# Two-layer recurrent block on eight cores: head loads with the dimension outermost, values projected four tiles to a bank, tables between every two row scores, distance rows loaded one head at a time

## The chip, the cores and the metric

The program runs on the 8 cores of one Trainium2 chip. Each core holds one of two batch entries (1024 positions of width 128) and owns a quarter of its positions at the end; every core runs the same instruction streams, and no core waits for another. The metric is the device time of the slowest core in microseconds. Engines are named as in the profile: PE is TensorE, PEld its weight loads, DVE VectorE, ACT ScalarE, POOL GpSimd, SP the engine that issues nearly all DMAs.

## The reference, cut to what matters

The change lies in the first of the two layers, in its two attentions of 16 heads of width 8: a causal one inside the gate (`c`), and one with relative positions as the mixer (`r`).

```python
# mixer (r): scores and context with embeddings by clipped distance
rel_idx = jnp.clip(pos[None, :] - pos[:, None], -32, 32) + 32
scores = jnp.einsum('bihd,bjhd->bhij', Q, K) * inv_sqrt_dk
scores = scores + jnp.einsum('bihd,ijd->bhij', Q, rel_k_emb[rel_idx]) * inv_sqrt_dk
attn = jax.nn.softmax(scores, axis=-1)
ctx = jnp.einsum('bhij,bjhd->bihd', attn, V) + jnp.einsum('bhij,ijd->bihd', attn, rel_v_emb[rel_idx])
# gate (c): causal attention, then a mixture of experts
att = jnp.where(causal, jnp.einsum('bhqd,bhkd->bhqk', q, k) / jnp.sqrt(8.), -jnp.inf)
y = jnp.einsum('bhqk,bhkd->bhqd', jax.nn.softmax(att, axis=-1), v)
```

After it come the experts of the gate, a linear attention, a feed-forward block and low-rank adapters; the change does not touch them.

## The kernel before, in words

`stage_attention` runs 32 heads one after the other: ten causal heads (0 to 9), the sixteen relative ones (10 to 25), six causal ones (26 to 31). Queries and keys are cut into three bf16 pieces that add up to the f32 value, so that a head's product of width 8 becomes one product over 48 rows of pieces, in both operands: three query pieces beside key piece 0, two beside piece 1, one beside piece 2.

**Start.** DVE, ACT and PE normalize x, turn it (`xnT`, `h1T`, kept as rows of `h_probs`), project queries and keys of the causal heads (`job` of kind "proj", L1168) and cut them in pieces. SP loads head 0 out of the pieces in SBUF (`load_first_head`, L268, six DMAs of 8 rows for the queries and six for the keys), stores all pieces in HBM (L574), waits for that, and loads heads 1 and 2 from there (`load_head`, L255 and L257). Meanwhile PE makes eight tables, one for each tile of 128 positions t: four products of 260 columns (L1172), which ACT copies to `by_distance` (L810). The four banks `h_b_ps` take them in turn, and `kept` says which copy a job has to wait for. Right behind each table PE projects the values of both attentions for that tile into `h_o_ps` (L1182, L1183), and ACT copies these (L816). Between the tables PE works ahead with row scores (`score_piece`, L1053, a causal mask L1056): 12 of head 0 and 8 of head 1. `TABLES_FIRST` tables come first, then one behind every `PIECES_PER_TABLE` row scores. DVE takes each row score's maximum (L882) out of three banks `h_a_ps`.

**A head's maximum.** Once all row scores of a head are in, DVE makes the negative maxima in three bf16 pieces, PE turns them (`turn_max`, L1065), DVE copies them (L935), and SP writes them by DMA as 3 further rows of `q` (`maxima`, L541). PE waits for that DMA (`max_in`) before its first transposed score of the head (L1080 in a causal head, L1098 in a relative one). ACT exponentiates (L855), and PE sums with the values (L1148).

**SP during head n** goes through: a wait for the sums of head n-1 and the loads of head n+3 (six DMAs in a causal head, nine in a relative one, of 24, 16 and 8 rows of 2 KB); a window store; `maxima(n+1)`; at n = 1, 3, 5 a store of pieces (L551); at n below 4 two stores of tables (L596); then the rows by distance of the heads that `REL_AT` names (L285, 768 KB a head). From n = 27 on it loads rows back by distance (L319). SP works in order, so a maximum waits behind the loads issued ahead of it.

**POOL** copies each table's last column (L714), then adds biases to values (`prepare`, L629), cuts the relative arrays (L311 to L314) and fills the rows by distance beyond the window (`fill`, L297 to L305, one head in each of heads 5 to 8 at first). DVE needs a filled head only at its first row score, in the head two before (L896).

## Time and profile before

| | |
|---|---|
| three runs | 639.53, 642.61 and 646.82 us; median 642.61 |
| the profiled execution | 641.12 us, of which 639.4 is the span of its slowest core (core 2) |
| spans of its eight cores | 627.8 to 639.4 us |
| busy share of the span on core 2 | PE 92%, DVE 77%, ACT 68%, PEld 57%, POOL 40% |
| granted TensorE clock, mean over the span | 0.978 on core 2, 0.980 to 0.992 on the others |

The profile is one execution, on core 2 where no other is named. Times are us from the first instruction. A row of the timeline gives start, duration, engine, line, operation and count, and in brackets how long the engine was idle just before and what ended that. SPq is the time that SP's queue takes to issue a DMA, not the transfer. A row of windows gives a stretch's length, the busy time of each engine with its count of instructions, the granted TensorE clock (1.00 is 2.4 GHz, 0.50 is 1.2 GHz), the mean busy share of the core's 16 DMA engines, and GB/s.

### The profile page before, as it was taken

How to read it: one execution, taken by the hardware profiler on the slowest of the kernel's cores; microseconds unless marked ns; L12 is line 12 of the kernel's file. 1: busy time of each engine (PE TensorE's matmuls, PEld its weight loads, DVE VectorE, ACT ScalarE, POOL GpSimd, SP SyncE). 2: the span in 40 equal slices, each digit the busy share in tenths (PEclk: the TensorE clock that was granted, in tenths of full speed). 3: DMA queues.
4: the chain of work that ended last, by engine and by line, in shares of the span. 5: the costliest groups of instructions: out<-in, count | busy, mean ns of one | idle time of the engine just before them, and what ended most of it. 6: DMA issues, size and time to landing. Idle time of an engine off the chain costs nothing. (4 is left out here: it accounts for less than half of the span.)

```text
span 639.4 us, 14711 instructions; the slowest of 8 cores (627.8 to 639.4 us)
## 1 busy us (share of the span) xinstructions
PE 589.0 (92%) x5522; PEld 365.3 (57%) x5522; DVE 492.1 (77%) x1508; ACT 432.7 (68%) x732; POOL 253.2 (40%) x259
## 2 busy tenths in 40 slices
PE   5889999899999999999999998988998999889996
PEld 2455555444555555555555554556776777468794
DVE  6368887698888887888887577658689999877663
ACT  4756555346777777777777875646978788566623
POOL 4115459820565566766650002243119634110000
PEclk9879999799999999999999999889999999989999
DMA  4212574200334434443332325651092311000000
GB/s 139 87 62 84 207 233 143 62 28 20 119 120 133 152 130 151 143 124 118 120 122 69 114 68 125 123 123 34 3 305 97 109 56 34 1 2 1 1 2 10
DMA packets 65926, 60.26 MB, mean 94 GB/s; under 512 B 19976, under 2 KB 55583, under 8 KB 65727
## 3 DMA queue, kind: packets, MB, share of 16 engines
q1 hardware_dynamic: 65855, 59.32, 30.8%
q8 instruction: 44, 0.72, 0.5%
q14 instruction: 27, 0.22, 0.1%
HBM read 37.40 MB, written 21.46 MB: 92 GB/s over the span
## 5 line engine op out<-in xcount | busy, mean ns | idle before, releaser
L855 ACT ACTIVATE h_probs<-h_b_ps 128x1024 f32<-128x1024 f32 (+7 forms) x256 | 210.9, 838 | 116.1 <-PE h_b_ps L1082 63.7
L902 DVE TENSOR_REDUCE h_part_max<-h_a_ps 128x1 f32<-128x512 f32 (+4 forms) x320 | 151.3, 499 | 15.6 <-PE h_a_ps L1053 15.6
L1053 PE MATMUL h_a_ps<-ks,q 96*128 96x512 bf16 (+3 forms) x544 | 145.5, 331 | 9.5 <-DVE h_part_max L902 7.3
L882 DVE TENSOR_REDUCE h_part_max<-h_a_ps 128x1 f32<-128x512 f32 (+1 forms) x192 | 101.0, 553 | 44.1 <-PE h_a_ps L1056 25.0
L1148 PE MATMUL h_o_ps<-h_probs,vs 128*32 128x256 f32 (+7 forms) x1280 | 113.2, 314 | 0.3
L1053 PEld LDWEIGHTS h_a_ps<-ks,q 96*128 96x128 bf16 x544 | 49.7, 99 | 61.5 <-DVE h_part_max L902 28.6
L1091 PE MATMUL h_b_ps<-q,ks 99*128 99x128 bf16 (+2 forms) x448 | 80.0, 289 | 0.0
L896 DVE CUSTOM_DVE_ANT_0 h_near<-h_a_ps,rel_rows 128x160 f32<-128x160 f32 (+2 forms) x160 | 48.5, 303 | 23.1 <-PE h_a_ps L1053 23.1
L1080 PE MATMUL h_b_ps<-q,ks 99*128 99x512 bf16 (+1 forms) x192 | 54.4, 342 | 8.4 <-DMA q<-h_neg_maxT 7.5
L1642 DVE TENSOR_TENSOR e_mid_pair<-e_mid,e_mid_pair 128x512 fp32r<-128x512 f32 x64 | 55.6, 913 | 6.0 <-ACT e_mid_pair L1527 5.4
L1091 PEld LDWEIGHTS h_b_ps<-q,ks 99*128 99x128 bf16 x448 | 37.1, 100 | 38.3 <-issue 25.9
L1148 PEld LDWEIGHTS h_o_ps<-h_probs,vs 128*32 128x32 f32 x1280 | 46.8, 111 | 21.1 <-ACT h_probs L855 7.9
L758 ACT ACTIVATE h_win<-h_near,h_neg_terms 128x192 f32<-128x192 f32 (+1 forms) x128 | 56.5, 442 | 0.0
L629 POOL TENSOR_TENSOR vs<-results,rows 128x64 f32<-128x64 f32 x32 | 10.1, 320 | 108.2 <-PE h_o_ps L1148 107.9
L1524 ACT ACTIVATE e_mid<-e_bank,cols 128x512 f32<-128x512 f32 x64 | 43.8, 684 | 12.2 <-PE e_bank L1823 8.9
L1842 PE MATMUL e_bank<-e_mid_pair,e_w_pair 128*128 128x512 f32 x192 | 48.1, 399 | 3.8 <-POOL e_w_pair L1451 2.1
L1148 PE MATMUL h_o_ps<-h_probs,x 128*32 128x256 f32 x384 | 51.5, 382 | 0.0
L1148 PE MATMUL h_o_ps<-h_probs,mixer 128*32 128x256 f32 x384 | 51.3, 383 | 0.0
L1823 PE MATMUL e_bank<-e_h2T_pair,e_w_pair 128*128 128x512 f32 x192 | 47.2, 393 | 0.2 <-ACT e_mid L1524 0.2
L1842 PEld LDWEIGHTS e_bank<-e_mid_pair,e_w_pair 128*128 128x128 f32 x192 | 35.4, 188 | 14.7 <-DVE e_mid_pair L1642 3.2
L1527 ACT CAST e_mid_pair<-e_mid 128x512 fp32r<-128x512 f32 x64 | 39.8, 621 | 2.1
L1823 PEld LDWEIGHTS e_bank<-e_h2T_pair,e_w_pair 128*128 128x128 f32 x192 | 35.7, 188 | 9.0 <-issue 0.8
(349 smaller groups left out, 1063.0 us busy)
## 6 DMA issues: line engine op xcount, KB each, us to landing
rel_rows<-rel SPq DMA_DIRECT2D x16, 768.0 KB, 5.4
window<-h_win SPq DMA_DIRECT2D x16, 768.0 KB, 5.7
rel<-by_distance SPq DMA_DIRECT2D x8, 520.0 KB, 5.4
e_w<-in_exp_w SPq DMA_DIRECT2D x16, 256.0 KB, 4.0
by_distance<-gates SPq DMA_DIRECT2D x8, 512.0 KB, 4.2
by_distance<-window SPq DMA_DIRECT2D x8, 504.0 KB, 5.7
by_distance<-in_mats SPq DMA_DIRECT2D x1, 2647.5 KB, 14.1
split<-h_win SPq DMA_DIRECT2D x3, 768.0 KB, 4.4
```

What stands on the lines that cost most here:

```text
L758: nc.scalar.activation(win_sb[head % 2][:, i, w0:w1], near[:, head % NEAR_RING, i, w0:w1], ACT.Exp, bias=neg_terms[:, n % NEAR_RING, i, 0: ...
L855: nc.scalar.activation(probs[:, j, lo:S], b_ps[j % 2][:, lo:S], ACT.Exp).then_inc(exp_done, 1)
L882: last = nc.vector.tensor_reduce(parts[:, hf:hf + 1], ps[:, 0:hi - lo], AX.X, ALU.max)
L896: last = nc.vector.tensor_tensor_reduce(near[:, head % NEAR_RING, i, w:w + end - first], ps[:, first - lo:end - lo], rel[:, n % RING, i, w ...
L902: last = nc.vector.tensor_reduce(parts[:, part:part + 1], ps[:, a - lo:b - lo], AX.X, ALU.max)
L1053: last = nc.tensor.matmul(ps[:, a - lo:b - lo], lhs, ks[0:AROWS, u, kind, a:b], start=(m == 0), stop=False, skip_group_check=True)
L1080: nc.tensor.matmul(ps[:, a:b], ks[0:SROWS, u, 0, j * P:(j + 1) * P], q[0:SROWS, u, a:b], start=True, stop=False, skip_group_check=True)
L1091: last = nc.tensor.matmul(b_ps[j % 2][:, a:b], ks[0:SROWS, u, kind, j * P:(j + 1) * P], q[0:SROWS, u, a:b], start=not own, stop=False, ski ...
L1148: last = nc.tensor.matmul(out, slots[:, n % RING, j, :], weights, start=(j == 0), stop=(j == NS - 1), skip_group_check=True)
L1642: nc.vector.tensor_tensor(mid_pair[:, unit % 2, 1, k, :], mid[:, k, :], mid_pair[:, unit % 2, 0, k, :].bitcast(F32), ALU.subtract).then_in ...
L1823: last = nc.tensor.matmul(bank[k][:, :], w1_pair[:, e % 2, i, k * P:(k + 1) * P], h2T_pair[:, j, c * BANK:(c + 1) * BANK], start=(m == 0), ...
L1842: last = nc.tensor.matmul(bank[4 + unit % 4][:, :], w2_pair[:, e % 2, i, k * D:(k + 1) * D], mid_pair[:, unit % 2, j, k, :], start=(k == 0 ...
```

## The change

Five edits, all in the attention stage.

1. `load_head` and `load_first_head` write a head's rows in another order: dimension outermost, copies of a piece inside (row d x copies + i instead of i x 8 + d), in queries and keys alike. `load_first_head` so needs three DMAs for queries and three for keys instead of six and six.
2. The values are projected by four more jobs in the ring of `h_b_ps`: four tiles of one attention to a bank (`VALUES_AFTER`), copied by ACT in one piece. `o_ps`, `v_projected` and `v_kept` are no longer used for them.
3. One table comes first instead of two, and then one behind every two row scores instead of every three.
4. Rows by distance of relative heads 0 to 3: one head's at n = 4, 5, 6 and 7, instead of two at n = 4 and two at n = 6.
5. ACT keeps the first half of `xnT` one copy earlier; POOL prepares the values of heads 0 to 2 ahead of the tables' last columns.

```diff
 def load_head(sp, G, M, n):
...
     def rows(array, piece, step, count):
         return bass.AP(M.split.tensor, (array * PIECES + piece) * piece_size + head_of(n) * (DK * S),
-                       [[step, count], [S, DK], [1, S]])
+                       [[S, DK], [step, count], [1, S]])
...
 def load_first_head(sp, G, pieces, a):
     for piece in range(PIECES):
-        r = (0, 3 * DK, 5 * DK)[piece]
-        for i in range(PIECES - piece):
-            rows = slice(r + i * DK, r + (i + 1) * DK)
-            out, source = (G.ks[rows, 0, 0, :], piece) if a else (G.q[rows, 0, :], i)
-            sp.dma_start(out, pieces[0:DK, a, source, :]).then_inc(G.loaded[0], 16)
+        reps = PIECES - piece
+        if a:
+            out, source = G.ks[piece_rows(piece), 0, 0, :], pieces[0:DK, a, piece, :].unsqueeze(1).to_broadcast(
+                [DK, reps, S])
+        else:
+            out, source = G.q[piece_rows(piece), 0, :], pieces[0:DK, a, 0:reps, :]
+        sp.dma_start(out, source).then_inc(G.loaded[0], 16)
...
-    TABLES_FIRST = 2
-    PIECES_PER_TABLE = 3
+    TABLES_FIRST = 1
+    PIECES_PER_TABLE = 2
+    VALUES_AFTER = {0: ("c_v", 0), 1: ("c_v", 1), 5: ("r_v", 0), 6: ("r_v", 1)}
...
-    REL_AT = {4: (0, 1), 6: (2, 3)}
+    REL_AT = {4: (0,), 5: (1,), 6: (2,), 7: (3,)}
...
-            pool.wait_ge(v_kept, NT)
+            pool.wait_ge(*values_kept("c_v"))
             for n in range(3):
                 prepare(n)
+            for t in range(NT):
+                pool.wait_ge(*table_kept(t))
+                nc.gpsimd.tensor_copy(G.rel_last[:, :, t], G.rel_sb[:, t, :, NREL - 1]).then_inc(slot_ready, 1)
...
+                if kind == "v":
+                    name, quad = c
+                    values = G.v_causal if name == "c_v" else G.v_rel
+                    nc.scalar.copy(values[:, :, quad * QUAD:(quad + 1) * QUAD, :].rearrange("p h t d -> p t h d"),
+                                   ps[:, :].rearrange("p (t h d) -> p t h d", t=QUAD, d=DK)).then_inc(proj_kept, 1)
...
             first_piece(3)
+            keep_normalized(0)
             second_piece(2)
-            keep_normalized(0)
             second_piece(3)
...
+                if kind == "v":
+                    name, quad = c
+                    src = h1T if name == "c_v" else xnT
+                    for k in range(QUAD):
+                        t = quad * QUAD + k
+                        last = nc.tensor.matmul(ps[:, k * P:(k + 1) * P], src[:, t * P:(t + 1) * P], G.mat(name),
+                                                start=True, stop=True)
+                    last.then_inc(projected, 1)
```

On PE, from the first table on (L1172 are tables, L1182 and L1183 values, L1053 with the mask L1056 row scores of head 0), the program before has:

```order
L1172 MATMUL h_b_ps<-h_near,rel_rows 128x260 x4
L1182 MATMUL h_o_ps<-mats,h_probs 128x128
L1183 MATMUL h_o_ps<-mats,h_probs 128x128
L1172 MATMUL h_b_ps<-h_near,rel_rows 128x260 x4
L1182 MATMUL h_o_ps<-mats,h_probs 128x128
L1183 MATMUL h_o_ps<-mats,h_probs 128x128
L1053 MATMUL h_a_ps<-ks,q 128x128
L1056 MATMUL h_a_ps<-mask_ij,identb 128x128
L1053 MATMUL h_a_ps<-ks,q 128x256
```

The same place in the changed program, where tables are L1192, values L1183, row scores L1065 with the mask L1068:

```order
L1192 MATMUL h_b_ps<-h_near,rel_rows 128x260 x4
L1183 MATMUL h_b_ps<-mats,h_probs 128x128 x4
L1065 MATMUL h_a_ps<-ks,q 128x128
L1068 MATMUL h_a_ps<-mask_ij,identb 128x128
L1065 MATMUL h_a_ps<-ks,q 128x256
L1068 MATMUL h_a_ps<-mask_ij,identb 128x128
L1192 MATMUL h_b_ps<-h_near,rel_rows 128x260 x4
L1183 MATMUL h_b_ps<-mats,h_probs 128x128 x4
```

The row scores of head 0 begin one table earlier, the values stand in the tables' banks, and the first row score of head 1 stands behind seven tables and all values, where it stood behind six tables with theirs.

On SP, from the maximum at n = 4 (L541) to that at n = 6, with the rows by distance (L285), the program before has (the first six DMAs between are the loads of head 8, the next six those of head 9):

```order
L541 DMA q<-h_neg_maxT 3x8x128
L285 DMA rel_rows<-rel 128x8x192 x2
...
L541 DMA q<-h_neg_maxT 3x8x128
L551 DMA split<-h_win 128x3x1024
...
L541 DMA q<-h_neg_maxT 3x8x128
L285 DMA rel_rows<-rel 128x8x192 x2
```

The changed program, with the maximum at L557 and the rows by distance at L288:

```order
L557 DMA q<-h_neg_maxT 3x8x128
L288 DMA rel_rows<-rel 128x8x192
...
L557 DMA q<-h_neg_maxT 3x8x128
L567 DMA split<-h_win 128x3x1024
L288 DMA rel_rows<-rel 128x8x192
...
L557 DMA q<-h_neg_maxT 3x8x128
L288 DMA rel_rows<-rel 128x8x192
```

One row load instead of two now stands between a maximum and the next head's loads at n = 4 and n = 6; a second one follows at n = 5 (behind the store of pieces) and at n = 7.

## Rows read from the trace of the kernel before

**Rows 1.** The page's first line, and windows of heads 0 to 8 and 9 to 24.

```profile
span 639.4 us, 14711 instructions; the slowest of 8 cores (627.8 to 639.4 us)
...
46.80:130.00 83.20, 77.83 (x923) 42.39 (x921) 66.51 (x202) 45.53 (x77) 57.26 (x56) 0.95 0.44 142
130.00:346.00 216.00, 207.22 (x2295) 111.47 (x2288) 181.69 (x736) 159.30 (x250) 113.57 (x104) 1.00 0.36 113
```

**Rows 2.** Waits of all engines: who waited for whom, us, times, longest.

```profile
PE h_b_ps L1080 <- DMA q<-h_neg_maxT: 7.5, 6, 2.9
```

**Rows 3.** Timeline of the start: SP, DVE, and the row score that waits.

```profile
19.65 4.09 SPq L268 DMA_DIRECT2D q<-h_probs  x6
...
20.13 1.51 DVE L995 TENSOR_TENSOR h_probs<-h_probs 128x512 bf16<-128x512 f32 x2
...
27.86 0.97 SPq L574 DMA_DIRECT2D split<-h_probs  x2
...
33.85 0.76 SPq L255 DMA_DIRECT2D q<-split  x1
...
37.20 0.29 SPq L257 DMA_DIRECT2D ks<-split  x1
...
40.00 0.23 PE L1053 MATMUL h_a_ps<-ks,q 96*128 96x128 bf16 x1 [1.98 <-DMA ks<-split]
```

**Rows 4.** Windows of the table stretch ahead of that wait and behind it.

```profile
28.80:38.00 9.20, 9.20 (x81) 5.87 (x80) 5.92 (x12) 6.94 (x24) 0.95 (x5) 1.00 0.53 189
...
41.40:48.00 6.60, 6.60 (x29) 3.82 (x30) 2.73 (x7) 3.04 (x10) 1.62 (x7) 0.50 0.13 41
```

**Rows 5.** Timeline where the heads begin, and from a maximum's copy to its head.

```profile
42.41 0.28 PE L1065 MATMUL h_a_ps<-identb,h_neg_max 128*24 128x128 bf16 x1
...
46.86 1.06 PE L1080 MATMUL h_b_ps<-q,ks 99*128 99x512 bf16 x2
...
53.70 0.20 DVE L935 COPY h_neg_maxT<-h_a_ps 24x128 bf16<-24x128 bf16 x1
...
55.89 0.60 PE L1080 MATMUL h_b_ps<-q,ks 99*128 99x512 bf16 x2 [0.68 <-DMA q<-h_neg_maxT]
```

**Rows 6.** The page's group of row maxima of causal heads on DVE.

```profile
L882 DVE TENSOR_REDUCE h_part_max<-h_a_ps 128x1 f32<-128x512 f32 (+1 forms) x192 | 101.0, 553 | 44.1 <-PE h_a_ps L1056 25.0
```

**Rows 7.** Timeline at n = 4 to 8: row loads, and the heads that wait.

```profile
88.14 1.02 SPq L285 DMA_DIRECT2D rel_rows<-rel  x2
...
95.59 0.75 SPq L541 DMA_DIRECT2D q<-h_neg_maxT  x1
...
100.58 0.60 PE L1080 MATMUL h_b_ps<-q,ks 99*128 99x512 bf16 x2 [1.50 <-DMA q<-h_neg_maxT]
...
106.39 1.00 SPq L285 DMA_DIRECT2D rel_rows<-rel  x2
...
115.45 0.75 SPq L541 DMA_DIRECT2D q<-h_neg_maxT  x1
...
120.25 1.03 PE L1080 MATMUL h_b_ps<-q,ks 99*128 99x512 bf16 x2 [2.93 <-DMA q<-h_neg_maxT]
```

**Rows 8.** Window behind the wait at 120.25.

```profile
120.30:126.50 6.20, 6.20 (x41) 2.85 (x45) 3.94 (x17) 3.04 (x4) 4.71 (x7) 0.50 0.07 21
```

**Rows 9.** Timeline of the last causal heads: two waits, and an issue.

```profile
380.14 0.61 PE L1080 MATMUL h_b_ps<-q,ks 99*128 99x512 bf16 x2 [0.51 <-DMA q<-h_neg_maxT]
...
388.43 2.13 SPq L319 DMA_DIRECT2D by_distance<-window  x2
...
399.17 0.60 PE L1080 MATMUL h_b_ps<-q,ks 99*128 99x512 bf16 x2 [1.76 <-DMA q<-h_neg_maxT]
```

**Rows 10.** Window in which head loads alone are under way.

```profile
58.00:62.00 4.00, 4.00 (x50) 2.33 (x52) 3.67 (x14) 2.84 (x4) 0.00 (x0) 1.00 0.20 66
```

**Rows 11.** Timeline: end of the second fill on POOL; first use of a fill on DVE.

```profile
109.01 2.36 POOL L305 TENSOR_TENSOR rel_rows<-rel_rows,after_first 128x1024 f32<-128x1024 f32 x1
...
121.86 0.32 DVE L896 CUSTOM_DVE_ANT_0 h_near<-h_a_ps,rel_rows 128x160 f32<-128x160 f32 x1 [3.32 <-PE h_a_ps L1053]
```

More of the change, by code:

```diff
@@ L239, in normalize_twice, with piece_rows, load_head @@
             last.then_inc(ready, 1)
-def load_head(sp, G, M, n, parts=range(PIECES)):
+def piece_rows(piece):
+    at = (0, 3 * DK, 5 * DK)[piece]
+    return slice(at, at + (PIECES - piece) * DK)
+def load_head(sp, G, M, n):
     u, relative = n % RING, is_relative(n)
@@ L384, in stage_attention @@
     for n in range(HEADS):
[L385 to L389 removed]
+        counts = EARLY[n] if n < len(EARLY) else share(n + 2) if n + 2 < HEADS else [0] * NS
         for j in range(NS):
@@ L530, in kept, with table_kept, values_kept @@
             return proj_kept, sum(len(plan[job[1]][2]) if job[0] == "proj" else 1 for job in jobs[SPLIT_JOBS:n + 1])
+        def table_kept(t):
+            return kept(job_of("rel", t, STRIPS - 1))
+        def values_kept(kind):
+            return kept(max(n for n, job in enumerate(jobs) if job[0] == "v" and job[2][0] == kind))
         def half_of(n):
@@ L1175, in project_tile @@
             def project_tile(t):
-                for g in range(STRIPS):
-                    job(PROJ_JOBS + t * STRIPS + g)
-                if t >= 1:
-                    pe.wait_ge(v_kept, t)
-                nc.tensor.matmul(o_ps[:, 0, :], xnT[:, t * P:(t + 1) * P], G.mat("r_v"), start=True, stop=True)
-                nc.tensor.matmul(o_ps[:, 1, :], h1T[:, t * P:(t + 1) * P], G.mat("c_v"), start=True, stop=True
-                                 ).then_inc(v_projected, 1)
+                for n in range(PROJ_JOBS, len(jobs)):
+                    if jobs[n][1] == t:
+                        job(n)
             pe.wait_ge(shaped, 2)
@@ L1228, in _ @@
             pe.wait_ge(*kept(len(jobs) - 1))
-            pe.wait_ge(v_kept, NT)
             pe.wait_ge(ones_in, 16)
@@ L2555, in recurrent_block_kernel @@
         views, at = {}, 0
-        both = sum(H * NS * width for width in (VCOLS, DK))
-        G.v_both = spare[:, both:both + 2 * H * NS * DK].rearrange("p (h t d) -> p h t d", h=2 * H, t=NS)
         for name, width in (("att", VCOLS), ("yc", DK), ("v_rel", DK), ("v_causal", DK)):
```

50 lines of the change are left out of this document (18 added, 32 removed).

## The prediction

> **What bounds the kernel now.** I read three views in this order. First the windows by stage [rows 1]: in heads 0 to 24 PE is busy for 77.83 of 83.20 us and for 207.22 of 216.00, so the heads are PE-bound, and an edit gains only what PE waits or what it loses by its clock. The page's first line says that the slowest core has 639.4 and the fastest 627.8: with one instruction stream on all of them, some 12 us are waits and clock, not work. Second the waits [rows 2]: of what PE waits for in its heads the largest item that this change can reach is the DMA that brings a head's maxima, 7.5 us in 6 waits. Third the timeline at each of those waits, and the window behind it for the granted clock.
>
> At the start, PE makes tables without a break: 9.20 busy of 9.20 us at clock 1.00, until it needs the rows of head 1 at 38.02 and stands 1.98 us for them [rows 3, 4]. They are late on SP: twelve loads of head 0 take from 19.65 to 27.82, the stores of the pieces follow at 27.86, and only when these have landed does head 1's load start, at 33.85; its last DMA goes out at 37.20 and PE goes on at 40.00 [rows 3]. Behind the wait TensorE is granted 0.50, that is 1.2 GHz, from 41.4 to 48.0 [rows 4], and the first head's scores, due at once, begin at 46.86 [rows 5].
>
> In heads 0 to 8 PE waits 0.68, 1.50 and 2.93 us for maxima [rows 5, 7]. The 0.68 is the bare way: DVE copies the maxima at 53.70 and PE has them at 55.89, 2.2 us later. The other two are queues. At 115.45 SP issues the maxima of head 8, and PE has them only at 120.25, 4.8 us later; ahead of them lie two row loads of 768 KB (106.39) and the nine loads of head 10 [rows 7]. The maxima of head 6, issued at 95.59, have the two row loads of 88.14 and head 8's loads ahead of them in the same way, and end PE's wait at 100.58. Behind the long wait the clock is 0.50 again, with PE busy 6.20 of 6.20 us [rows 8].
>
> **The change part by part.** Durations are of the profiled execution, 641.12 us, 1.5 below the median of the three runs, 642.61.
>
> *Loads of head 0.* Twelve DMAs take 8.2 us on SP, 0.68 each [rows 3]; six are left. Queries go from 19.65 to 21.7, and the last key piece is ready at 20.13 + 1.51 = 21.6, so keys follow without a wait until 23.7. Everything behind moves up 4.1 us: stores 23.8, head 1's loads from 29.8, its last DMA at 33.1, its rows there at 33.1 + 2.8 = 35.9 instead of 40.0. Each new DMA writes up to 24 rows instead of 8; if it took 0.76 like the longest load of a later head, that is 0.5 us of the 4.1. PE will need head 1 later than now: one table more and two tiles' values lie ahead of it, about 1 us. So at 39 the rows have been there for 3 us, and the wait of 1.98 goes.
>
> *Values by the bank, tables every two scores.* PE's products are the same. On ACT eight copies become four of twice the size; it is busy 6.94 of 9.20 us [rows 4], so this saves nothing by itself, and at worst (four longer copies behind which PE's next job waits, 0.6 us each, 2.4 us) some of the gain is lost. I take nothing: the job that waits is four banks on, and two row scores lie between.
>
> *What comes of it at the start.* Without the wait and at 2.4 GHz, PE needs for 40.00 to 46.86 the 1.4 us up to 41.4 and half of the 5.46 behind, 4.1 in all; the first head then starts at 38.02 + 4.1 = 42.1. That is 46.86 - 42.1 = 4.7 us, and 0.6 more for the half of 46.86 to 48.0 that the slow clock took. What is late next is the maxima of head 0. PE turns them with five row scores still to come; from DVE's copy to PE it is 2.2 us [rows 5], and the five take DVE 5 x 0.553 = 2.8 us [rows 6], of which the last three banks need not be waited for. So PE comes to the first head at about the time when the maxima land: between 0 and 1.5 us of new wait, I take 0.3. Term: 4.7 + 0.6 - 0.3 = 5.0.
>
> *Rows by distance a head at a time.* Half as much lies ahead of the maxima of heads 6 and 8. I take both waits to shrink to the bare way. For head 6 that is 95.6 + 2.2 = 97.8, before PE begins to wait at 99.08, so the whole 1.50 goes [rows 7]. For head 8, 115.45 + 2.2 = 117.65, against 117.32 where the wait begins, so 2.6 of 2.93 goes. The clock comes with it: 6.2 us at half speed are 3.1 [rows 8]. Term: 1.5 + 2.6 + 3.1 = 7.2. The moved loads now stand at n = 5 behind the store of pieces and at n = 7 behind the maxima; who waits for them is POOL's fill. The second fill ends at 111.4, ten before DVE touches even the first at 121.86 [rows 11]: a load that comes 5 us later costs nothing, and if that cover went, each us beyond ten would cost one.
>
> *Dimension outermost.* While nothing but head loads is under way, the 16 DMA engines are busy 0.20 [rows 10]: about three of 16. That fits an array whose outermost count is 3 or 2, dealt out over so many engines; with 8 outermost the same bytes would lie on eight, and a queue ahead of the maxima would be shorter by more than half.
>
> The Trainium skill says this outright: in "DMA: Bandwidth & Descriptors", section "Rules for kernel authors", the outermost dimension of the access patterns caps the number of engines, so a leading count below 16 keeps the whole DMA on that many. By that rule the share above is 3/16 = 0.19, and the trace agrees with 0.20.
>
> In the middle heads nothing waits for these loads: between 130 and 346 PE is idle 8.8 of 216 us [rows 1] with the head loads as they are. In the last heads two waits, 0.51 and 1.76 [rows 9], have by-distance loads and a window store ahead of the maxima too, which stay; I take half, 1.1 (ends 0 and 2.3). SP's own time for an issue may change: it is 0.29 for 8 rows and 0.76 for 24 [rows 3], 1.07 for the most broken-up DMA (2.13 for two, [rows 9]). The new DMAs have 24, 16 and 8 rows like the old ones, so I take no change.
>
> *ACT's earlier copy, POOL's order.* ACT's copies are the same in number; POOL's preparation is moved ahead of waits that end before any head starts. Nothing.
>
> **The sum.** 5.0 + 7.2 + 1.1 = 13.3 us: 641.1 - 13.3 = 627.8. The other cores lose less now (down to 627.8 in span), mostly gain at the start too, and should end at or below core 2. The profiled execution lay 1.5 below the median, so I round to **628**.
>
> **The rivals.**
>
> *A: the wait at the start only moves.* The maxima of head 0 take the place of head 1's rows, PE stands for some 2 us, and the stretch at 1.2 GHz that follows such a stop now [rows 4] follows that. For it: the order leaves only five row scores to cover 2.2 us. Against it: these scores keep PE at work in between. Then the first term is lost: 641.1 - 8.3 = 632.8.
>
> *A2: the table stretch itself falls to 1.2 GHz.* Values and tables now share four banks, PE stops briefly at each, and its clock goes down for the 13 us from the second table to the first head. That costs 13 x 1 us more than 42.1, a first head at 55 instead of 46.86: 641.1 + 8.2 - 8.3 = 641. Against it: with a free bank each time now, the row shows 9.20 busy of 9.20 at 1.00 [rows 4], and two row scores still lie between tables.
>
> The Trainium skill speaks for A2: "TensorE: Matmul & The Clock Gate", section "A second HAM failure mode: psum-queue depth-cycling", tells of a kernel that went round PSUM banks with short stops and swung between both clocks. The trace before has no such stretch, so it gets a small chance.
>
> *B: the loads stay on few engines.* DMAs are dealt out by the destination's partitions after all and nothing changes in that respect. The share of 0.20 speaks against it. Then 1.1 us is missing: 628.9, which the time would hardly tell from the forecast; the share of the DMA engines would.
>
> *C: SP becomes the bound.* Destination rows and source counts no longer match, and each of the new loads takes SP as long as the by-distance ones, 1.07 instead of 0.57 on average (3.4 us for six, rows 33.85 to 37.49). That is +3.0 us a causal head and +4.5 a relative one. Maxima stand behind the loads on SP: at 115.45 they would go out at 120, land at 122.1, 4.8 late with the slow clock behind, so that instead of the 7.2 gained 1.9 is lost; in the 14 other causal heads SP's slack is used up and each waits some 0.7 (an estimate: the 3.0 us more on SP, less the 2.2 of the bare way that SP's slack now about equals, is 0.8), 10 us; and 1.5 of the start's 5.0 goes, head 1 coming later. 641.1 - 3.5 + 1.9 + 10 = 649.5, slower. It decides from some 0.9 us an issue on; below that the slack swallows it. Against it: 24 rows in 0.76.
>
> **How the numbers follow.** A difference of about 1% (6.4 us) is what a measurement of this kernel can tell from none. Chances: forecast 0.70, A 0.13, A2 0.06, B 0.06, C 0.05. Forecast and B lie over 1% below 642.6, A's 632.8 mostly does, A2 is within 1%, C beyond it on the other side. With some allowance for stretches at 1.2 GHz that come and go from run to run: faster 0.83, same 0.12, slower 0.05. The forecast's own range is 621 (no new wait, all of the last heads' waits gone, no slow stretch at all) to 633; to hold 8 in 10 it goes from 620 to 637, which takes in A.
>
> **What would show it.** Right: six loads of head 0 ending at about 23.7; no wait for `ks<-split`; first head at 42 to 43; clock 1.00 from 40 to 130; waits for maxima in heads 6 and 8 under 0.5 us; a DMA share near 0.5 in the short bursts of head loads. Wrong: a stop of more than 1.5 us ahead of the first L1092 with clock 0.50 behind it (A), clock 0.50 between 27 and 40 (A2), a share still near 0.20 (B), issues of head loads above 0.9 us (C). The forecast is wrong as a whole if the first head starts later than 45, or if heads 0 to 8 still take as long as now, 46.86 to 120.25.

## The result and the profile after

Forecast were 628.0 us, with a range of 620 to 637. Measured: the ratio to the kernel before is 0.988, with a 95% interval of 0.983 to 0.993; the five runs of the changed kernel that the comparison rests on took 633.2 to 636.5 us, median 634.0, beside some 641 for the kernel before. So the change is faster by 1.2%, by 7 to 8 us where the sum said 13.3. In 63 of the 160 executions on record, of every kernel, two or more cores are slowed by a granted clock of 0.81 over a long stretch (158.9 us on core 2 of the trace shown here, from 462 us on); the comparisons leave these out, four of the runs below have no ratio for that reason, and rows are taken from cores and stretches that it does not touch.

Where no other core is named, the rows of the changed kernel are of core 2, as the rows before, and of the time ahead of 460 us. Lines after: first head L276, head loads L261 and L263, maxima L557, rows by distance L288, tables L1192, values L1183, row scores L1065 (mask L1068), turned maxima L1077, transposed scores L1092; on ACT tables L832, values L825.

First SP, in the timeline (start, duration, engine, line, operation and count), which answers to [rows 3]:

```profile
19.93 2.19 SPq L276 DMA_DIRECT2D q<-h_probs  x3
22.24 2.10 SPq L276 DMA_DIRECT2D ks<-h_probs  x3
24.38 0.98 SPq L590 DMA_DIRECT2D split<-h_probs  x2
...
30.78 0.68 SPq L261 DMA_DIRECT2D q<-split  x1
...
34.86 0.29 SPq L263 DMA_DIRECT2D ks<-split  x1
...
43.11 0.78 SPq L557 DMA_DIRECT2D q<-h_neg_maxT  x1
```

The six loads end at 24.34 (forecast 23.7) where twelve ended at 27.8, and head 1's loads go out from 30.78 to 35.15 where they took until 37.5; its first and last DMA take SP 0.68 and 0.29, no longer than before, but the six together take 4.4 where they took 3.6. No wait for head 1's rows is left on any core. Yet the first head gains little, and by the prediction's own sign ("wrong as a whole if the first head starts later than 45") the forecast fails here, if narrowly. This is PE's timeline of the same core between the third table and the first transposed score:

```profile
31.00 0.95 PE L1192 MATMUL h_b_ps<-h_near,rel_rows 32*128 32x260 f32 x8
...
32.32 1.39 PE L1192 MATMUL h_b_ps<-h_near,rel_rows 32*128 32x260 f32 x8
33.64 0.50 PE L1065 MATMUL h_a_ps<-ks,q 96*128 96x512 bf16 x2
...
38.34 0.95 PE L1192 MATMUL h_b_ps<-h_near,rel_rows 32*128 32x260 f32 x8
39.51 1.16 PE L1183 MATMUL h_b_ps<-mats,h_probs 128*128 128x128 f32 x8 [0.21 <-ACT by_distance L832]
...
40.88 1.16 PE L1192 MATMUL h_b_ps<-h_near,rel_rows 32*128 32x260 f32 x8
...
42.30 0.23 PE L1077 MATMUL h_a_ps<-identb,h_neg_max 128*24 128x128 bf16 x1
...
45.21 0.59 PE L1092 MATMUL h_b_ps<-q,ks 99*128 99x512 bf16 x2 [0.53 <-DMA q<-h_neg_maxT]
```

The first transposed score is at 45.21, where [rows 5] had 46.86 and the prediction 42.1. The new wait for the maxima is 0.53 (forecast 0.3), so it is not that. The time has gone into the tables: from a table's start to the next thing PE does it is 1.32 at 32.32, 1.17 at 38.34, 1.10 at 40.88, and 0.82 at the shortest; the seven tables behind the first take 7.7 us together, where the kernel before took 5.4 on this core. ACT's timeline beside it:

```profile
31.74 2.52 ACT L832 COPY by_distance<-h_b_ps 128x260 f32<-128x260 f32 x8 [0.55 <-PE h_b_ps L1192]
...
39.08 1.21 ACT L832 COPY by_distance<-h_b_ps 128x260 f32<-128x260 f32 x4 [0.54 <-PE h_b_ps L1192]
40.70 0.59 ACT L825 COPY results<-h_b_ps 128x512 f32<-128x512 f32 x1 [0.41 <-PE h_b_ps L1183]
```

At 32.32 PE starts a table while ACT copies from 31.74 to 34.26 without a break, one bank in 0.30 us; PE's next work comes at 33.64. At 39.51 the values job waits for a copy that began at 39.08, and at 40.88 the table's last product goes to the bank that ACT empties until 41.29. Hardly any of this shows as idle time: the windows (length, busy time of the engines, granted clock, DMA share, GB/s) have PE busy nearly throughout, as [rows 4] had.

```profile
28.80:38.00 9.20, 9.19 (x68) 6.12 (x66) 4.23 (x9) 6.69 (x22) 2.02 (x9) 1.00 0.25 75
45.20:129.00 83.80, 81.41 (x998) 44.70 (x1002) 73.08 (x234) 49.49 (x84) 53.53 (x50) 1.00 0.50 144
```

PE is "busy" 9.19 of 9.20 us, with 68 instructions where it had 81. The second row is set against the first window of [rows 1]: clock 1.00 instead of 0.95, and PE is idle for 2.4 us instead of 5.4. (Neither window ends with head 8: head 9's first exponent on ACT comes at 125.3 here, and came at 134.3 before.) The maxima of head 8, whose way was 4.8 us long in [rows 7], now take 2.0 at most, from SP's issue to PE, which does not wait:

```profile
111.75 0.80 SPq L557 DMA_DIRECT2D q<-h_neg_maxT  x1
...
113.77 0.60 PE L1092 MATMUL h_b_ps<-q,ks 99*128 99x512 bf16 x2
```

In the last heads the wait of 0.51 in [rows 9] is gone; of the other, 1.76 there, core 2 still has 2.41, the others 0.4 to 2.8:

```profile
390.03 0.60 PE L1092 MATMUL h_b_ps<-q,ks 99*128 99x512 bf16 x2 [2.41 <-DMA q<-h_neg_maxT]
```

A phase table over all cores shows more than the slowest core (us, mean of eight cores). Its first row is the start of the first transposed score; the others are worked out from the first exponents of heads 0, 9, 25 and 31 on ACT. The last column is the best of the experiments below, in its last run:

| | before | changed | edits 1 and 4 alone |
|---|---|---|---|
| start to the first transposed score | 47.4 | 45.4 | 41.6 |
| heads 0 to 8 | 83.4 | 80.1 | 79.3 |
| heads 9 to 24 | 224.1 | 224.0 | 224.0 |
| heads 25 to 30 | 55.6 | 55.7 | 54.8 |

Core 2 alone has 86.3 before and 79.4 after for heads 0 to 8. On three other cores (0, 5 and 6) the changed kernel has a stretch at 1.2 GHz in the tables or behind the first head. Core 0 has both; it starts at 46.6 and takes 2.4 us more for heads 0 to 8 than core 2:

```profile
25.90:32.80 6.90, 6.64 (x38) 4.57 (x36) 1.89 (x4) 2.39 (x6) 0.93 (x4) 0.51 0.43 145
46.40:53.20 6.80, 6.62 (x35) 2.87 (x36) 3.37 (x10) 2.75 (x3) 6.60 (x7) 0.50 0.11 31
```

### The profile page after: what moved, and what is told of

Its sections match the earlier page's. It is cut to its first block and busy times, and to the rows that moved or that the text cites. A ratio compares the mean times of both kernels' runs of the same rounds, so it can differ in the third digit from the quotient of the medians.

```text
span 642.6 us, 14702 instructions; the slowest of 8 cores (625.1 to 642.6 us)
## 1 busy us (share of the span) xinstructions
PE 600.3 (93%) x5522; PEld 380.7 (59%) x5522; DVE 489.0 (76%) x1508; ACT 432.7 (67%) x728; POOL 251.0 (39%) x259
## 5 line engine op out<-in xcount | busy, mean ns | idle before, releaser
L914 DVE TENSOR_REDUCE h_part_max<-h_a_ps 128x1 f32<-128x512 f32 (+4 forms) x320 | 151.0, 499 | 14.2 <-PE h_a_ps L1065 14.2
L1065 PE MATMUL h_a_ps<-ks,q 96*128 96x512 bf16 (+3 forms) x544 | 144.2, 326 | 8.2 <-DVE h_part_max L914 7.3
L1065 PEld LDWEIGHTS h_a_ps<-ks,q 96*128 96x128 bf16 x544 | 48.9, 97 | 61.4 <-DVE h_part_max L914 29.3
L1656 DVE TENSOR_TENSOR e_mid_pair<-e_mid,e_mid_pair 128x512 fp32r<-128x512 f32 x64 | 55.6, 902 | 10.8 <-ACT e_mid_pair L1541 10.4
L908 DVE CUSTOM_DVE_ANT_0 h_near<-h_a_ps,rel_rows 128x160 f32<-128x160 f32 (+2 forms) x160 | 48.5, 303 | 19.2 <-PE h_a_ps L1065 19.2
L1103 PEld LDWEIGHTS h_b_ps<-q,ks 99*128 99x128 bf16 x448 | 37.0, 100 | 38.3 <-issue 25.9
L1092 PE MATMUL h_b_ps<-q,ks 99*128 99x512 bf16 (+1 forms) x192 | 52.9, 333 | 6.3 <-DMA q<-h_neg_maxT 5.1
L1856 PE MATMUL e_bank<-e_mid_pair,e_w_pair 128*128 128x512 f32 x192 | 52.7, 430 | 0.0
L1837 PE MATMUL e_bank<-e_h2T_pair,e_w_pair 128*128 128x512 f32 x192 | 52.5, 426 | 0.2 <-ACT e_mid L1538 0.2
L1856 PEld LDWEIGHTS e_bank<-e_mid_pair,e_w_pair 128*128 128x128 f32 x192 | 40.9, 215 | 9.2 <-issue 0.8
L1837 PEld LDWEIGHTS e_bank<-e_h2T_pair,e_w_pair 128*128 128x128 f32 x192 | 40.2, 211 | 9.4 <-issue 0.8
```

What stands on the lines that cost most here:

```text
L908: last = nc.vector.tensor_tensor_reduce(near[:, head % NEAR_RING, i, w:w + end - first], ps[:, first - lo:end - lo], rel[:, n % RING, i, w ...
L914: last = nc.vector.tensor_reduce(parts[:, part:part + 1], ps[:, a - lo:b - lo], AX.X, ALU.max)
L1065: last = nc.tensor.matmul(ps[:, a - lo:b - lo], lhs, ks[0:AROWS, u, kind, a:b], start=(m == 0), stop=False, skip_group_check=True)
L1092: nc.tensor.matmul(ps[:, a:b], ks[0:SROWS, u, 0, j * P:(j + 1) * P], q[0:SROWS, u, a:b], start=True, stop=False, skip_group_check=True)
L1103: last = nc.tensor.matmul(b_ps[j % 2][:, a:b], ks[0:SROWS, u, kind, j * P:(j + 1) * P], q[0:SROWS, u, a:b], start=not own, stop=False, ski ...
L1656: nc.vector.tensor_tensor(mid_pair[:, unit % 2, 1, k, :], mid[:, k, :], mid_pair[:, unit % 2, 0, k, :].bitcast(F32), ALU.subtract).then_in ...
```

## The experiments

Theory: a table's four products, which take 0.65 us together on four free banks, come one after another where ACT still empties the banks; the shared ring (edit 2) and the shorter gap of two row scores (edit 3) both bring that about. Rivals: the way of the maxima bounds the start; ACT's total does; the loads never mattered. For heads 6 and 8 the rivals are edit 1 and edit 4.

**Head 0 by twelve loads.** The changed kernel with this loop back:

```diff
-        reps = PIECES - piece
-        sp.dma_start(out, source).then_inc(G.loaded[0], 16)
+        for i in range(PIECES - piece):
+            rows = slice(r + i * DK, r + (i + 1) * DK)
+            out, source = (G.ks[rows, 0, 0, :], piece) if a else (G.q[rows, 0, :], i)
+            sp.dma_start(out, pieces[0:DK, a, source, :]).then_inc(G.loaded[0], 16)
```

> The changed kernel with head 0 loaded by twelve DMAs of 8 rows again; the later loads as changed. Theory 'the six loads are worth what SP saves': the loads end near 27.8 instead of 24, the first row score of head 0, due at 27.9 in the changed kernel, stands 1.5 to 2.5 us for its rows, head 1's rows land 4 us later, at 40 to 41, where the first row score of head 1 is due at 40.5 now and at 42 to 43 here; so the first head is 2 us later than 45.2, at 47, or 48 to 49 if a stretch at 1.2 GHz follows the stop; time 636 to 638. Rival 'hidden': the tables set the pace whatever SP does, the first head moves by less than 0.5 and the time stays at 634.

Measured: 1.0005 [0.998, 1.003] of the kernel before, so without the six loads the whole gain of the change is lost. The first row score waits 1.4 to 1.5 us on seven cores and 1.05 on core 7, at or just under the lower end of what was expected. On five of the eight cores the clock falls in this wait or within 0.8 us behind it, on four of them for 6.8 us and on core 2 for 20.5. On core 7 it had fallen at 27.0, 1.1 us before the wait began, and stays down for 24 us (PE's timeline, then windows):

```profile
29.15 0.29 PE L1063 MATMUL h_a_ps<-ks,q 96*128 96x128 bf16 x1 [1.05 <-DMA ks<-h_probs]
```

```profile
26.90:50.90 24.00, 21.98 (x111) 13.34 (x109) 7.93 (x20) 9.67 (x29) 2.23 (x10) 0.50 0.25 85
```

The first transposed score comes at 46.0 to 54.4, 49.5 in the mean. The direction was the theory's, the size more than it said: in this order late rows of head 0 are followed by 1.2 GHz, on two cores for nearly the whole table stretch, and the slowest core pays. On core 7 the wait can at most have kept the clock down. "Hidden" falls.

**Rows by distance two heads at a time.**

```diff
-    REL_AT = {4: (0,), 5: (1,), 6: (2,), 7: (3,)}
+    REL_AT = {4: (0, 1), 6: (2, 3)}
```

> The changed kernel with the rows by distance loaded two heads at a time again (at n = 4 and 6), all else as changed. Theory 'edit 4 alone removed the waits of heads 6 and 8': the maxima of both heads wait again for 1.5 and 2.9 us with a stretch at 1.2 GHz behind the second, from the first head to the tenth it takes 86 instead of 79.4 us, and the time is about 640 to 641. Rival 'the order of the dimensions removed them': the six or nine loads ahead of the maxima no longer fill a few queues, so the waits stay under 0.6 and the time stays at 634. If both share it, the wait of head 8 comes back at 1 to 2 us and the time is 636 to 638.

Measured: 0.9915 [0.989, 0.995], 634.5 us. My theory falls: the waits do not come back. At head 8 they are 1.05 us at most, on core 5, and 0.8 or less on the others. Core 4 (SP's timeline, then PE's):

```profile
102.58 1.00 SPq L288 DMA_DIRECT2D rel_rows<-rel  x2
...
112.04 0.80 SPq L557 DMA_DIRECT2D q<-h_neg_maxT  x1
...
114.27 0.39 PE L1092 MATMUL h_b_ps<-q,ks 99*128 99x512 bf16 x1 [0.80 <-DMA q<-h_neg_maxT]
```

Two row loads and nine head loads lie ahead of these maxima, as in [rows 7], and they still land 2.2 us after their issue.

**The old order of dimensions in the loads of heads 1 to 31.**

```diff
-                       [[S, DK], [step, count], [1, S]])
+                       [[step, count], [S, DK], [1, S]])
```

> The changed kernel with the old order of dimensions (copies outermost) in the loads of heads 1 to 31; head 0 is loaded by six DMAs as changed. Theory 'the order matters little once the rows by distance come a head at a time': heads 0 to 8 stay at 79.4 us, the wait at the maxima of head 8 grows by at most 0.6, those in the last heads by 0.5 each; time 634 to 635.5. Rival 'the order carries heads 6 and 8 too': waits of over 1.5 us there come back, 86 us from the first head to the tenth, time 639 or more.

Measured: 0.996 [0.994, 0.998], 637.2 us: the order is worth 3 to 5 us (3.2 by the medians, 0.008 of 640 by the ratios). Core 7 (SP's timeline, then PE's):

```profile
102.84 0.39 SPq L288 DMA_DIRECT2D rel_rows<-rel  x1
...
112.63 0.77 SPq L557 DMA_DIRECT2D q<-h_neg_maxT  x1
...
115.88 0.39 PE L1092 MATMUL h_b_ps<-q,ks 99*128 99x512 bf16 x1 [2.17 <-DMA q<-h_neg_maxT]
```

With one row load ahead but the old order the maxima take 3.25. The packets of the DMAs, counted in the traces of all cores, show how. The nine loads of head 10 just ahead of these maxima are 144 packets of 2 KB. Their first packet runs 2.2 to 4.7 us after the first of them is issued where two row loads lie ahead (before, and in the run with two heads' rows), and 1.4 to 2.0 us where one does (here, and in the changed kernel). With the old order (before, and here) three packets or fewer are under way in 76 to 88% of their time, with the new one in 36 to 60%; there six or more at once carry 45 to 71% of the packets' time, against 4 to 30%. Behind the issue of the maxima the last of them ends 1.8 to 4.3 us later before, 1.7 to 3.0 with edit 4 but the old order, 0.8 to 2.0 with the order but two heads' rows, and 0.8 to 1.5 with both. So both edits shorten the queue; heads 5 to 8, in which both waits lie, take 39.9 us before, 37.5 with edit 4 but the old order, 36.4 with the order but two heads' rows, and 36.2 with both (means of eight cores, by the first exponents). Neither theory is right as put: the order does nearly all of it alone, edit 4 two thirds. Heads 25 to 30 take 57.3 with the old order here, against 55.7 in the changed kernel; but the kernel before, with the same order, has 55.6, so there the order is not all.

**Values in a bank of their own.** The four-tile jobs write `o_ps`, widened to a whole bank, instead of the ring:

```diff
-        o_ps = ctx.enter_context(nc.psum_tensor("h_o_ps", [P, 2, P], F32))
+        v_ps = ctx.enter_context(nc.psum_tensor("h_o_ps", [P, BANK // P, P], F32))
+        o_ps = v_ps[:, 0:2, :]
...
-                        last = nc.tensor.matmul(ps[:, k * P:(k + 1) * P], src[:, t * P:(t + 1) * P], G.mat(name),
+                        last = nc.tensor.matmul(v_ps[:, k, :], src[:, (quad * QUAD + k) * P:(quad * QUAD + k + 1) * P],
```

> The values keep their four-tile jobs and their places behind tables 0, 1, 5 and 6, but go to the bank of o_ps instead of one of the four that the tables use. Theory 'shared banks': in the changed kernel's trace the tables from the second on take 0.83 to 1.33 us each, against 0.65 to 0.83 before, because a table's four products no longer find four free banks at once; a values job, which takes one of them, costs some 0.5 at its own start and 0.45 at the table behind it, three times over. With a bank of their own for the values the tables beside them go back to about 0.7, the first transposed score of core 7 moves from 45.2 to 42.5 (2.5 to 2.9 us), and the time goes from 634 to about 631.3. Rival 'way of the maxima': what holds the first head is DVE's chain after head 0's last row score and the 2.2 us DMA; then the first transposed score stays within 0.5 of 45.2 and the time at 634. Rival 'ACT's pace': with two row scores between tables ACT's 1.21 us a table sets the pace whatever banks the values have; then all tables stay above 1.1 and less than 1 us is gained.

Measured: 0.989 [0.986, 0.992], 632.2 us; the ratio does not tell it from the changed kernel. The trace does. PE of core 3:

```profile
27.27 0.72 PE L1193 MATMUL h_b_ps<-h_near,rel_rows 32*128 32x260 f32 x8
...
30.67 1.54 PE L1193 MATMUL h_b_ps<-h_near,rel_rows 32*128 32x260 f32 x8
...
32.63 0.75 PE L1193 MATMUL h_b_ps<-h_near,rel_rows 32*128 32x260 f32 x8
...
33.85 1.49 PE L1193 MATMUL h_b_ps<-h_near,rel_rows 32*128 32x260 f32 x8
...
36.84 0.72 PE L1193 MATMUL h_b_ps<-h_near,rel_rows 32*128 32x260 f32 x8
```

Timed to the next start, all tables right behind values are back at 0.65; of the three that follow a table with only two row scores between, two take 1.47 and 1.42 (at 30.67 and 33.85), the one between them 0.68. On this core the first transposed score is 19.2 behind the first table, against 20.7: 1.5 of the 2.5 to 2.9 that I gave the bank. "Way of the maxima" falls; "ACT's pace" holds for these two tables alone.

**The old order of tables**, values still in the ring.

```diff
-    TABLES_FIRST = 1
-    PIECES_PER_TABLE = 2
+    TABLES_FIRST = 2
+    PIECES_PER_TABLE = 3
```

> The changed kernel with edit 3 alone undone (two tables first, then one behind every three row scores); values still in four-tile jobs in the tables' banks, behind tables 0, 1, 5 and 6. Theory 'shared banks and two scores': three row scores (0.75 us) cover more of ACT's 1.21 us than two (0.5), so the tables that have no values beside them go from 1.3 to 1.0, those with values stay at 1.1 to 1.2, and the last table now lies behind the turned maxima of head 0, where PE waits anyway; the first transposed score comes 19.2 to 19.6 behind the first table, against 20.7; time 632 to 633. Rival 'edit 3 is what the earlier rows of head 0 are good for': with a table more ahead of the first row score DVE starts later, the maxima come later, and the first transposed score is at 20.7 or more; time 634 or more.

No ratio is to be had. On core 3 the first table starts at 24.58 and the first transposed score at 44.01, 19.4 later, as expected, and none of cores 0 to 5 has a stretch at 1.2 GHz between 25 and 60. Edit 3 alone costs 1.3 here.

**Values in a bank of their own, and moved.**

```diff
-    VALUES_AFTER = {0: ("c_v", 0), 1: ("c_v", 1), 5: ("r_v", 0), 6: ("r_v", 1)}
+    VALUES_AFTER = {0: ("c_v", 0), 2: ("c_v", 1), 4: ("r_v", 0), 7: ("r_v", 1)}
...
                     turn_max(m)
+                    project_values(NT - 1)
```

> As the run with values in a bank of their own, and the four values jobs moved: behind tables 0, 2 and 4, and the last one behind the turned maxima of head 0. From that run: the maxima are turned 16.3 us behind the first table and the first transposed score follows 2.9 later, whatever lies between. Theory 'what lies between the first table and the turned maxima sets the start': one values job less (1.0 us) ahead of the maxima and one of the two tables at ACT's pace (1.45) back near 0.7; turned maxima at 14.8 to 15.3, first transposed score 17.7 to 18.2 behind the first table instead of 19.2; time 1.0 to 1.5 less than that run (ratio to before 0.986 to 0.987). Rival 'DVE's chain': from head 0's last row score DVE needs 2.4 us (two reductions and six short ones) until the maxima can be turned, of which PE has only 1.9 of work; PE stops for 0.5 to 1.0 there, and if a stretch at 1.2 GHz follows the first transposed score is no earlier than 19.2; time as that run or 1 to 3 more.

Measured: 0.984 [0.981, 0.988]; 19.3 behind the first table on core 3, so nothing gained at the start over the bank alone. But the rival's stop ahead of the turned maxima is not there either: PE turns them at 16.2, as without the move. The values were the cover of the tables that follow them; now four tables, not three, have none right ahead of them, and three of these take 1.38 to 1.47, one of them (PE of core 3):

```profile
36.88 1.46 PE L1193 MATMUL h_b_ps<-h_near,rel_rows 32*128 32x260 f32 x8
38.27 0.23 PE L1074 MATMUL h_a_ps<-ks,q 96*128 96x128 bf16 x1
```

My account of what lies between missed that. That this run's ratio is lower may come from its clock (one stretch at 1.2 GHz between 25 and 60 on eight cores of the profiled execution, five in the run with the bank alone); no run shows that it does.

**Own bank and old order.**

```diff
-    TABLES_FIRST = 1
-    PIECES_PER_TABLE = 2
+    TABLES_FIRST = 2
+    PIECES_PER_TABLE = 3
```

on the kernel with values in a bank of their own.

> Fourth corner beside three runs: four-tile values in a bank of their own, and the old order (two tables first, one behind every three row scores). Behind the first table the first transposed score came at 20.7 (changed kernel: shared bank, new order), 19.2 (own bank, new order), 19.4 (shared bank, old order) and 17.3 (values tile by tile in a bank of their own, old order). Theory 'two separate costs, the shared bank 1.5 to 2.1 and the tables behind two row scores 1.3 to 1.9': here both are gone, 17.0 to 17.4, all tables 0.65 to 0.85, no stretch at 1.2 GHz between 25 and 60; time as the run with edits 1 and 4 alone, 630 to 631. Rival 'the four-tile job itself is what costs, not its bank': then 18.5 or more.

No ratio. On core 4 the first transposed score comes 18.0 behind the first table, between what theory and rival had: the tables are at 0.65 to 0.86, except one of 1.27, the first that has no values right ahead of it:

```profile
30.58 1.34 PE L1193 MATMUL h_b_ps<-h_near,rel_rows 32*128 32x260 f32 x8
31.86 0.50 PE L1074 MATMUL h_a_ps<-ks,q 96*128 96x512 bf16 x2
```

Two four-tile jobs ahead of the first row score take 0.9 us more than two single tiles. With the run of the next experiment the corners add up: 17.3 with a tile's values behind each table, 0.6 more for four-tile jobs in a bank of their own (18.0, in the old order), 1.5 more for the shared ring (19.4) and 1.3 for the new order of tables (20.7); by the other way round, over the bank alone with the new order (19.2), it is 1.2 and 1.5. The 0.6 has edit 5 in it, which was not tried by itself. So the ring and the order are two separate costs, as the theory had it, at the lower ends of what it gave them or just below; and a tile's values behind each table are the better cover, which neither theory had.

**Edits 1 and 4 alone**, on the kernel before: all loads as changed and

```diff
-    REL_AT = {4: (0, 1), 6: (2, 3)}
+    REL_AT = {4: (0,), 5: (1,), 6: (2,), 7: (3,)}
```

> The kernel before with edits 1 and 4 alone: head loads with the dimension outermost (head 0 in six), rows by distance a head at a time; values stay tile by tile in o_ps, two tables come first and one behind every three row scores. Theory 'edits 2 and 3 cost at the start': this is the start that the prediction summed, with no wait for head 1's rows and no stretch at 1.2 GHz; the first transposed score comes 18 to 19 us behind the first table, against 20.7 in the changed kernel, tables take 0.65 to 0.8 each, and the time is 630 to 632 where the changed kernel has 634 (ratio to before 0.983 to 0.986 against 0.988). Rival 'edits 2 and 3 carry the start': here ACT has 2.1 us of copies to a table (1.21 and 0.88), eight of them from 25.5 on end at 42.3, and the first transposed score comes over 20.7 behind the first table; time 634 to 637. In both, heads 0 to 9 take 79.4.

Measured: 0.984 [0.979, 0.990], and the first transposed score is 17.3 behind the first table on every core. Beside it on the same chip the changed kernel ran again:

> The changed kernel itself, on the same chip as the three others and timed beside them, for the direct comparison: 634 (ratio 0.988), first transposed score 20.7 behind the first table on cores without a stretch at 1.2 GHz.

It had 0.989 [0.983, 0.995], its three comparable runs 633.3 to 635.7, against 630.1 to 631.9. The kernel with edits 1 and 4 ran twice more, once without a ratio (17.3 to 17.4 on all cores), then once with:

> The kernel before with edits 1 and 4 alone, beside the two others on the same chip, for the direct comparison: 630 to 632, first transposed score 17.3 behind the first table, no stretch at 1.2 GHz between 25 and 60.

> The kernel before with edits 1 and 4 alone once more, for its ratio to the kernel before: 0.982 to 0.986 and a time of 630 to 632, if the 3.3 us that it has over the changed kernel at the start are worth to the slowest core what they are worth to each; rival: the slowest core is set by the wait for the maxima of head 29 and its stretch at 1.2 GHz, which some core meets in most executions, and the ratio is that of the changed kernel, 0.988 to 0.989.

Measured: 0.980 [0.977, 0.984], median 628.5 us. That beats the kernel before, and, by intervals that overlap by 0.0004, most likely the changed one; on the one chip where both ran, all three comparable runs of this one are faster than all three of the other. Its page's first line, and PE of core 2:

```profile
span 624.9 us, 14705 instructions; the slowest of 8 cores (620.5 to 624.9 us)
```

```profile
30.00 0.72 PE L1177 MATMUL h_b_ps<-h_near,rel_rows 32*128 32x260 f32 x8
...
33.99 0.72 PE L1177 MATMUL h_b_ps<-h_near,rel_rows 32*128 32x260 f32 x8
...
37.27 0.23 PE L1070 MATMUL h_a_ps<-identb,h_neg_max 128*24 128x128 bf16 x1
...
38.14 0.72 PE L1177 MATMUL h_b_ps<-h_near,rel_rows 32*128 32x260 f32 x8
38.79 0.49 PE L1187 MATMUL h_o_ps<-mats,h_probs 128*128 128x128 f32 x2
...
40.46 0.59 PE L1085 MATMUL h_b_ps<-q,ks 99*128 99x512 bf16 x2 [0.58 <-ACT results L821]
```

The seven tables behind the first take 5.0 us together, and the last one with its values (38.14 to 39.34) stands behind the turned maxima, where PE would else wait for their DMA; the wait that is left, 0.58, is for ACT's copy of the last values. Windows of the stretch show full clock, as on all cores between 25 and 60 in the three runs of this kernel; in the changed kernel and the two runs above that keep its start (rows two heads at a time, later loads old) 10 of 24 cores had a stretch at 1.2 GHz there, and in the changed kernel's second run four of cores 0 to 5.

```profile
28.00:40.40 12.40, 11.88 (x101) 7.52 (x101) 9.84 (x26) 9.29 (x32) 1.50 (x7) 1.00 0.15 43
```

**Rows read back by distance one head later**, on the kernel with edits 1 and 4:

```diff
-    BY_REL_AT = {FIRST_R + H + 1 + i: (2 * i, 2 * i + 1) for i in range(NT // 2)}
+    BY_REL_AT = {FIRST_R + H + 2: (0, 1, 2), FIRST_R + H + 3: (3, 4, 5), FIRST_R + H + 4: (6, 7)}
```

> Edits 1 and 4 alone on the kernel before, and the rows read back by distance go out one head later: tiles 0 to 2 at n = 28, 3 to 5 at n = 29, 6 and 7 at n = 30, instead of two at each of 27 to 30. In the run with edits 1 and 4 alone PE waits 1.8 to 2.1 us for the maxima of head 29 on some cores (behind it 1.2 GHz for 3.4 us), since SP issues these only at 385.6, behind two such loads of 1.2 us and head 31's loads, the first of which takes 2.81. Theory 'a queue on SP and on the DMA engines': with the two loads gone from there the six loads of head 31 end some 4 us earlier, the wait goes on all cores, heads 25 to 31 take 54.0 to 54.6 everywhere instead of 54.0 to 58.1, and the time falls by 1.5 to 2.5 against the run beside it, to 628 or 629. Rival 'the wait only moves': three loads at n = 28 and 29 stand ahead of the maxima of heads 30 and 31 or hold the far sums at the end, and the time is the same within 0.5 or 1 more.

No ratio, but the trace settles it for the rival. The wait at head 29 goes on all cores, and one of 1.7 to 2.9 us comes at head 31 on every core (core 5, SP, then PE):

```profile
389.93 6.79 SPq L324 DMA_DIRECT2D by_distance<-window  x3
396.77 1.79 SPq L546 DMA_DIRECT2D q<-h_neg_maxT  x1
...
401.77 0.73 PE L1085 MATMUL h_b_ps<-q,ks 99*128 99x512 bf16 x2 [2.54 <-DMA q<-h_neg_maxT]
```

Three loads in a row keep SP for 6.79 us, 2.26 each, and the maxima behind them for 1.79; PE has these 5.0 after that issue began. So both the theory, for the wait at head 29, and the rival are right. Spread one by one the loads might bring no wait; that was not tried.

## Why the prediction was right and where it was wrong

The sign and the range held, and the number missed by 6 us. On core 2, for which the sum was made, the start brought 1.65 instead of 5.0, heads 0 to 8 brought 6.8 of 7.2, and heads 25 to 30 took 0.7 more where 1.1 was to go; and up to the last head core 0 is now the slowest, 1.1 us behind core 2. So one large term was mis-sized, one small one had the wrong sign, and one was right for another reason than the one given. That 634 still lies in the range is in part luck: the range went up to 637 to take in rival A, which is not what came.

- **The start, 5.0 forecast, 2.0 measured in the mean.** SP's side came nearly as worked out: head 0's loads ended within 0.7 us of the forecast, head 1's last load went out at 34.9 instead of 33.1, which the slack took up, and the wait for head 1's rows went. The step that failed is "I take nothing: the job that waits is four banks on, and two row scores lie between". Four banks on is one table, and two row scores (0.5 us) are shorter than ACT's 1.21 for a table, so the job that waits is in the very next table. Up to the turned maxima the changed kernel takes 17.8 from its first table and the one with edits 1 and 4 takes 14.2. Of these 3.6, 7.7 - 5.0 = 2.7 are slower tables; another 0.65 is the table that the old order leaves behind the turned maxima. The bound that I had (2.4) came near this in size but not in kind: it counted four longer copies of values, and in the run with values in a bank of their own the seven tables still take 6.2. I took the wrong end of it: [rows 4] had ACT busy 6.94 of 9.20, which speaks of its total, not of when a bank comes free. Without edits 2 and 3 (and 5, which was not tried by itself) the start is at 41.6, where the prediction had 42.1, and the time 628.5 where it had 628.

  A page of the Trainium skill that the prediction did not weigh, "TensorEngine Tiling (Array Packing)", says in its section "PSUM Bottleneck" that tiling speeds up the products but not the way out of PSUM, whose copies may become the bound. The trace agrees: 0.65 against 0.8 to 1.3 for the same four products on core 2, and up to 1.47 in the run with the bank.

- **Heads 6 and 8, 7.2 forecast.** Core 2 gained 6.8, all of it in heads 5 to 8, the mean core 3.7 there. The size was right for the core of the rows; the cause was not. The prediction gave it to half as many row loads ahead of the maxima; the order of dimensions alone brings nearly the same (36.4 against 36.2 for heads 5 to 8), since with it even two row loads ahead leave the way at 2.2 us. The prediction had said that "a queue ahead of the maxima would be shorter by more than half", and counted it in the last heads only.

  The rule of "DMA: Bandwidth & Descriptors", section "Rules for kernel authors", in the Trainium skill, an outermost count as the cap on engines, is borne out by the time (3.25 against 2.2 for the maxima) and by the packets under way at once. The share that I named as its mark did not rise: it is 0.19 from 56 to 60 us on core 2, against 0.20 in [rows 10], since SP still issues a load each 0.7 us and a mean over 4 us does not show bursts. (The window of [rows 10] begins with the last packets of a table's store, until 58.4; in the three us from 60 on, with head loads alone, the share is 0.18 to 0.25, so the reading of three engines stands.)

- **Last heads, 1.1 forecast, none measured in the mean** (55.6 and 55.7). The wait of 0.51 became one of 0.5 to 0.9 for ACT; the other stays on some cores, since loads by distance hold SP there, as the last experiment shows: with them moved it goes on every core.

- **Rivals.** C (SP's issue) is excluded: the 234 loads of heads 1 to 31 take SP 0.58 each in the mean on core 2, against 0.57 before. B (few engines) is excluded by the times and packets above. A has the nearest number, 632.8, but not the mechanism: the wait ahead of the first transposed score is 0.53, not 2. A2's sign came on one core: the stretch of tables at 1.2 GHz, 6.8 us of it on core 0, and on core 7 of the run with twelve loads nearly all of it. But its cause, the shared ring, is not shown: on core 0 the clock falls at 25.9, 1.2 us behind a wait of 0.46 in the first table that the other cores and the other kernels have too; it falls at that place on three of eight cores with values in a bank of their own too, and on core 6 of the kernel before (26.1, for 3.4 us), so that "the trace before has no such stretch" holds for core 2 only. I had put the clock at 1.00 from 40 to 130 everywhere; core 2 has that, cores 0, 5 and 6 do not, and the slowest core pays.

- **What was open:** why 1.2 GHz comes on some cores and not on others with the same start is not settled. With tile values and three row scores between tables it was on none of 24 cores, with four-tile values and three row scores on none of six in the ring and on one of eight in a bank of their own, and with the bank and two row scores on five of eight, or one of eight with values moved. What the gain owes to edit 4 by itself is open too: the changed kernel without it has 634.5, which cannot be told from 634.0.

## What to carry to other kernels

A busy share says nothing about when a buffer comes free: for each job in a ring, compare the time from its last use to its next with the drain of that buffer on the other engine. Small work behind a burst, here a tile's values behind its table, is cover; batching it saves instructions and takes the cover away. And when edits come together, take them apart: here edits 1 and 4, mostly edit 1, carried the gain, and the other three together gave some three to four tenths of it back (0.984 against 0.989 on one chip, 0.980 against 0.988 in all).

## What was not expected of the hardware

- A table's four products of 32 rows and 260 columns take 0.65 us from start to the next work on free banks, and 0.8 to 1.5 when ACT frees the banks one in 0.30, nearly all of it shown as busy (9.19 of 9.20 us in that stretch).
- SP's issue of a DMA is not fixed: 1.07 us for each of two loads by distance in [rows 9], 2.26 for each of three in a row in the last experiment, and 1.79 for 6 KB of maxima behind them, 0.78 otherwise.
- PE has the maxima's 6 KB 2.0 to 2.2 us after their issue behind nine loads with the dimension outermost (cores 2 and 4), and 3.25 behind nine with the copies outermost (core 7); at most three packets are under way in some eight tenths of the time with the copies outermost, and in about half of it with the dimension outermost.
- In the run with twelve loads core 7 stood at 1.2 GHz for 24 us from 27.0 on, with PE busy 21.98 of them, until 3.5 us before the heads began; its only waits of over 0.4 us near there were 0.46, 1.05 and 0.44.
